# Message, update and part of the shared expert of a graph layer put into one stage, with tiles ranked by their number of edge groups

**Profile.** How to read it: one execution, slowest core, us unless ns; L and a number is a source line. 1 busy time by engine, 2 the same in 40 slices (tenths; PEclk the granted TensorE clock), 3 DMA queues, 4 the chain that set the end, 5 groups by cost and what they waited for, 6 DMA issues and landing times. The chain is left out here.

```text
span 3691.9 us, 62314 instructions
## 1 busy us (share of the span) xinstructions
PE 2720.0 (74%) x14188; PEld 1984.7 (54%) x14189; DVE 1686.9 (46%) x3641; ACT 723.7 (20%) x2323; POOL 2013.9 (55%) x2166
## 2 busy tenths in 40 slices
PE   4588799990016666666666667925999999999995
PEld 3357534440003333433333334625999999999995
DVE  4469656665865555565555545630111111111111
ACT  2213112210000000000000002302343333333331
POOL 1378777776427777777777773437000244444442
PEclk8899789995557667676666666957999999999998
DMA  4200000000023333333333365456111466666555
GB/s 153 59 3 2 3 3 3 3 3 16 36 75 105 103 106 103 105 105 104 105 105 103 105 92 86 128 115 94 56 54 54 129 183 184 176 180 185 181 176 158
DMA packets 265144, 344.89 MB, mean 93 GB/s; under 512 B 128527, under 2 KB 204911, under 8 KB 264189
## 3 DMA queue, kind: packets, MB, share of 16 engines
q0 software_dynamic: 82864, 152.14, 17.9%
q1 hardware_dynamic: 164460, 182.97, 16.7%
q10 hardware_dynamic: 17792, 9.47, 1.6%
HBM read 296.94 MB, written 53.86 MB: 95 GB/s over the span
## 5 line engine op out<-in xcount | busy, mean ns | idle before, releaser
L1166 PE MATMUL pSum<-group_weighted,group_onehot 128*128 128x264 f32 x1760 | 747.8, 577 | 508.9 <-DVE group_weighted L1137 508.9
L1101 POOL DMA_INDIRECT group_feat<-feat_rows,group_records x880 | 880.2, 1000 | 307.2 <-issue 251.0
L1166 PEld LDWEIGHTS pSum<-group_weighted,group_onehot 128*128 128x128 f32 x1760 | 445.4, 274 | 810.7 <-issue 733.1
L538 POOL DMA_INDIRECT gathered_el<-el_rows,gather_index x476 | 518.4, 1089 | 159.3 <-issue 136.5
L1701 PE MATMUL pY<-w_down,hiddenT 128*128 x2464 | 559.0, 380 | 39.1 <-ACT hiddenT L1658 39.1
L1701 PEld LDWEIGHTS pY<-w_down,hiddenT 128*128 128x128 f32 x2464 | 457.7, 191 | 95.5 <-issue 39.3
L1606 DVE TENSOR_TENSOR result_plus_bias<-pY,b_down_rows 128x256 f32<-128x256 f32 x154 | 65.4, 425 | 934.1 <-PE pY L1701 934.1
L1658 ACT ACTIVATE hiddenT<-pH,b_up 128x128 f32<-128x128 f32 x1232 | 349.1, 370 | 667.4 <-PE pH L1693 667.1
L1693 PE MATMUL pH<-tokensT,w_up_of_block 128*128 128x128 f32 x3360 | 392.4, 275 | 2.8 <-DMA w_up_of_block<-in_L_ffn_W1p 2.8
L1693 PEld LDWEIGHTS pH<-tokensT,w_up_of_block 128*128 128x128 f32 x3360 | 383.5, 192 | 3.1 <-issue 3.0
L1137 DVE TENSOR_TENSOR group_weighted<-group_feat,group_records 128x512 f32<-128x512 f32 x440 | 303.2, 689 | 160.0 <-DMA group_feat<-feat_rows,group_records 157.3
(11 more groups left out here) (344 smaller groups left out, 2919.1 us busy)
## 6 DMA issues: line engine op xcount, KB each, us to landing
w_up_of_block<-in_L_ffn_W1p SPq DMA_DIRECT2D x105, 1024.0 KB
group_feat<-feat_rows,group_records POOLq DMA_INDIRECT x880, 2.8
w_down<-in_L_ffn_W2p ACTq DMA_DIRECT2D x8, 1024.0 KB, 11.7
gathered_el<-el_rows,gather_index POOLq DMA_INDIRECT x476, 2.3
group_records<-edge_rows SPq DMA_DIRECT2D x440, 10.0 KB, 1.8
tokens<-x2n_rows SPq DMA_DIRECT2D x49, 128.0 KB, 2.1
out<-sum_rows POOLq DMA_DIRECT2D x5, 1248.0 KB, 13.5
xn<-in_x SPq DMA_DIRECT2D x4, 1536.0 KB
```

The lines of the kernel that those rows point to most:

```text
L538: pool.indirect_dma_start(got[:, b, c, :], None, k.el_d[:, :], IndexOn(ap=idx[:, b, c:c + 1], axis=0)).then_inc(g_land[b], 16)
L1101: pool.indirect_dma_start(feat[:, u, j, :], None, k.feat_d[:, :], IndexOn(ap=rec[:, u, at:at + 1].bitcast(I32), axis=0)).then_inc(feat_in[ ...
L1166: last = nc.tensor.matmul(ps[u][:, 0:GF], oh[:, u, j, :], wt[:, u, j, :], start=j == 0, stop=j == GJ - 1)
```

**Timings so far.**

- median of 3 runs: 3688.35 us (3685.59 to 3722.87)
- profiled execution: 3693.65 us, span 3691.9 us
- busy: PE, weight load, DVE, ACT, POOL: 2720.0, 1984.7, 1686.9, 723.7, 2013.9 us
- mean granted TensorE clock: 0.819 of full speed

**Computes.**

```python
xn = _layernorm(x)
# graph attention
h = xn @ W_lin + b_lin
feat = (h @ W_gat).reshape(N, 8, 32)
el, er = sum(feat * attn_l, -1), sum(feat * attn_r, -1)
e = leaky_relu(el[src] + er[dst], 0.2)
e = exp(e - segment_max(e, dst)[dst])
a = e / segment_sum(e, dst)[dst]
out = segment_sum(feat[src] * a[:, :, None], dst).reshape(N, 256) + gat_bias
gnn = h + leaky_relu(out, 0.01)
# mixing: query times one 256 x 256 matrix made from all nodes
x = x + gnn + einsum("nd,de->ne", query, bn)
# experts
z = _layernorm(x)
shared = gelu(z @ W1s + b1s) @ W2s + b2s
routed = sum over the 2 best of 8 experts of weight * (gelu(z @ W1p[e] + b1p[e]) @ W2p[e] + b2p[e])
return x + shared + routed
```

**Patch.** The message and the update become one stage that also does 28 of the 49 shared-expert tiles. One iteration takes 9 groups of 256 edges (18 indirect DMAs, in three batches of 6), the update of the tile two iterations back, and parts of the shared expert for the tiles three to five iterations back; it runs 52 iterations. A tile needs its groups to have come by its turn, so tiles are put in the order of their number of groups, by a sorting in the scan stage, and the tables and stores follow that order. The products of the update that don't depend on the messages, with x and the bias, are made in the scan stage on TensorE and ScalarE and stored to memory; the new stage loads them. What GpSimd did in the update is done by VectorE. One-hot matrices are made by one instruction for 6 columns, and weighed features likewise. The weights of the shared expert are loaded at the start of the new stage and those of the routed experts in its first six iterations. The expert stage has 21 shared tiles left and 105 routed blocks, 126 in all; it still scatters the 98 slot columns during its shared tiles, and takes them up after 16 of these, where it was after 36.

```diff
-NG = E // GE + NT
-NG += -NG % 8
+PER = 9
+BATCH = 3
+COLS_B = BATCH * GJ
+NG = PER * NT
...
+LATE = 21
+EARLY = NT - LATE
+NB = LATE + NRB
...
+            def load_x_tile(t):
+                rows = LAST if t == NT - 1 else P
+                act.dma_start(xs[:rows, t % XB, :], ins["x"][t * P:t * P + rows, :]).then_inc(x_ld[t % XB], 16)
+            for t in range(XB):
+                load_x_tile(t)
+            for t in range(NT):
+                b, rows = t % 2, LAST if t == NT - 1 else P
+                act.wait_ge(b_mm, t + 1)
+                if t + XB < NT:
+                    load_x_tile(t + XB)
+                if t > 1:
+                    act.wait_ge(b_st[b], 16 * (t // 2))
+                nc.scalar.activation(bst[:rows, b, :], pu[b][:rows, 0:D], ACT.Copy).then_inc(b_cp, 1)
+                act.wait_ge(b_cp, t + 1)
+                act.dma_start(k.base_d[t * P:t * P + rows, :], bst[:rows, b, :]).then_inc(b_st[b], 16)
...
+            def base_tiles(a, z):
+                for t in range(a, z):
+                    b, rows = t % 2, LAST if t == NT - 1 else P
+                    if t > 1:
+                        pe.wait_ge(b_cp, t - 1)
+                    for c in range(DK):
+                        nc.tensor.matmul(pu[b][:rows, 0:D], k.xnT[:, c, t * P:t * P + rows], k.w_lin[:, c, :], start=c == 0, stop=False)
+                    nc.tensor.matmul(pu[b][:rows, 0:D], k.ones[0:1, 0:rows], k.cb[0:1, :], start=False, stop=False)
+                    pe.wait_ge(x_ld[t % XB], 16 * (t // XB + 1))
+                    nc.tensor.matmul(pu[b][:rows, 0:D], k.ident[:rows, :rows], xs[:rows, t % XB, :], start=False, stop=True).then_inc(b_mm, 1)
...
+            base_tiles(4, 20)
             turn(0, k.ident)
+            base_tiles(20, 26)
             turn_back(0)
             turn(1, flip)
+            base_tiles(26, 34)
             turn_back(1)
             pe.wait_ge(given[1], 3)
             nc.tensor.matmul(pc[1][1][:, 0:H], flip[:, :], carry_r[:, :], start=True, stop=True).then_inc(turned[1], 1)
+            base_tiles(34, NT)
             turn(2, k.ident)
             turn_back(2)
...
-def message(k):
...
-def update(k):
...
+STAGES = dict(sums=(0, 0, NT), next_records=(-1, 1, NT), last_sums=(1, 0, NT), base=(1, 0, NT), update=(2, 0, NT), update_late=(2, EARLY + 2, NT),
+              turn=(3, 0, NT), late=(3, EARLY, NT), up=(3, 0, EARLY), down=(4, 0, EARLY), result=(5, 0, EARLY), store=(6, 0, EARLY))
+ITERATIONS = NT + 3
+class Place:
+    def __init__(self, s, b, i, lag):
+        self.t, self.b = s - lag, (b - lag) % 2
+        self.i = i + (b - lag - self.b) // 2
+        self.fixed = isinstance(self.t, int)
+        self.first = self.fixed and self.t < 2
+        self.rows = LAST if self.fixed and self.t == NT - 1 else P
+def timetable(eng, body):
+    def on(i):
+        return {n: lag for n, (lag, a, z) in STAGES.items() if a <= i - lag < z}
+    def like(i):
+        return tuple(on(i)), any(i - lag == NT - 1 for lag in on(i).values())
+    def run(s, b, i, at):
+        places = {n: Place(s, b, i, lag) for n, lag in at.items()}
+        body(places.get, s)
+    s = 0
+    while s < ITERATIONS:
+        z = s
+        while s % 2 == 0 and z < ITERATIONS and like(z) == like(s) and not like(s)[1]:
+            z += 1
+        z -= (z - s) % 2
+        if z - s >= 4:
+            with eng.Fori(s // 2, z // 2) as i:
+                for b in range(2):
+                    run(2 * i + b, b, i, on(s))
+            s = z
+        else:
+            run(s, s % 2, s // 2, on(s))
+            s += 1
+def flow(k):
...
+        @block.gpsimd
+        def _(pool):
+            def body(at, s):
+                p = at("sums")
+                if not p:
+                    return
+                for q in range(BATCH):
+                    if q == 0:
+                        pool.wait_ge(rec_in[p.b], 16 * PER * (p.i + 1))
+                        settle(pool, k.passed)
+                    pool.wait_ge(made, 3 * p.t + q + 1)
+                    settle(pool, k.passed)
+                    for n in range(COLS_B):
+                        c = n % GJ * R + H + 1
+                        pool.indirect_dma_start(feat[:, q, n, :], None, k.feat_d[:, :],
+                                                IndexOn(ap=rec[:, p.b, BATCH * q + n // GJ, c:c + 1].bitcast(I32), axis=0)).then_inc(feat_in[q], 16)
+            timetable(pool, body)
+        @block.scalar
+        def _(act):
+            load_weights(k, act, (X,))
+            def weights(p, q):
+                act.wait_ge(mm_done, 3 * (3 * p.t + q + 1))
+                nc.scalar.activation(wt[:, (p.b + q) % 2, :, D:GF], rec[:, p.b, BATCH * q:BATCH * (q + 1), :].rearrange(
+                    "p g (j r) -> p (g j) r", j=GJ)[:, :, 0:H], ACT.Copy).then_inc(ex_done, 1)
+            def gelu(p, j):
+                act.wait_ge(up, CU + 2 * p.t + j + 1)
+                act.wait_ge(dn, p.t + 1)
+                for c in range(4 * j, 4 * j + 4):
+                    last = nc.scalar.activation(ht[:, p.b, c * P:(c + 1) * P], ph[j][:, c % 4 * P:(c % 4 + 1) * P],
+                                                ACT.Gelu, bias=k.b_up[:, X:X + 1, c])
+                last.then_inc(gl, 1)
+            def body(at, s):
+                p = at("turn")
+                if p:
+                    act.wait_ge(tr_done, p.t + 1 + C2)
+                    act.wait_ge(lg_mm, p.t + 1)
+                    act.wait_ge(up, 2 * p.t + 2 if at("up") else CU + 2 * EARLY)
+                    nc.scalar.activation(x2t[:, p.b, :, 0:p.rows], pt[:, 0:DK * P].rearrange("p (k n) -> p k n", k=DK)[:, :, 0:p.rows],
+                                         ACT.Copy).then_inc(x2t_done, 1)
+                if at("sums"):
+                    weights(at("sums"), 1)
+                p = at("turn")
+                if p:
+                    act.wait_ge(lg_mm, p.t + 1 + C2)
+                    nc.scalar.activation(k.logits[:p.rows, ds(p.t, 1), :], pl[:p.rows, :].unsqueeze(1), ACT.Copy).then_inc(lg_done, 1)
+                p = at("update")
+                if p:
+                    act.wait_ge(mv_done, p.t + 1)
+                    nc.scalar.activation(sd[:p.rows, p.b, :], mv[:p.rows, p.b, 1:2], ACT.Sqrt, bias=k.eps[:p.rows, :]).then_inc(sd_done, 1)
+                if at("up"):
+                    gelu(at("up"), 0)
+                if at("sums"):
+                    weights(at("sums"), 2)
+                p = at("next_records")
+                if p:
+                    act.wait_ge(rec_in[p.b], 16 * PER * (p.i + 1))
+                    weights(p, 0)
+                if at("up"):
+                    gelu(at("up"), 1)
+                if isinstance(s, int) and s < len(LOADS):
+                    load_weights(k, act, LOADS[s])
+            LOADS = ((0,), (1, 2), (3,), (4,), (5, 6), (7,))
...
+            def weigh(p, q):
+                n, r = 3 * p.t + q, (p.b + q) % 2
+                dve.wait_ge(mm_done, 3 * (n + 1))
+                dve.tensor_tensor(oh[:, r, :, :], k.iota[:, :].unsqueeze(1).broadcast_to([P, COLS_B, P]),
+                                  rel[:, p.b, BATCH * q:BATCH * (q + 1), :].rearrange("p g j -> p (g j)").unsqueeze(2).broadcast_to([P, COLS_B, P]),
+                                  ALU.is_equal)
+                dve.wait_ge(feat_in[q], 16 * COLS_B * (p.t + 1))
+                dve.tensor_tensor(wt[:, r, :, 0:D].rearrange("p n (h c) -> p n h c", h=H),
+                                  feat[:, q, :, :].rearrange("p n (h c) -> p n h c", h=H),
+                                  rec[:, p.b, BATCH * q:BATCH * (q + 1), :].rearrange("p g (j r) -> p (g j) r", j=GJ)[:, :, 0:H].unsqueeze(3).broadcast_to([P, COLS_B, H, HD]),
+                                  ALU.mult).then_inc(made, 1)
+            def add(p, q):
+                for u in range(BATCH):
+                    tile[u] = dve.value_load(tabs[0:1, ds(TABLE + PER * p.t + BATCH * q + u, 1)], min_val=0, max_val=NT - 1)
+                for u in range(BATCH):
+                    g = PER * p.t + BATCH * q + u
+                    dve.wait_ge(mm_done, g + 1 + CM)
+                    dve.wait_ge(sum_done, g + CS)
+                    dve.tensor_tensor(agg[:, ds(tile[u], 1), :], agg[:, ds(tile[u], 1), :],
+                                      ps[u][:, 0:GF].unsqueeze(1), ALU.add).then_inc(sum_done, 1)
+            def residual(p):
+                rows, link = p.rows, Chain(dve, own, LINKS * p.t)
+                x2 = agg[:rows, ds(p.t, 1), 0:D].rearrange("p a d -> p (a d)")
+                dve.wait_ge(sum_done, below(PER * (p.t + 2), NG) + CS)
+                link(dve.tensor_scalar(s1[:rows, :], agg[:rows, ds(p.t, 1), D:GF].rearrange("p a h -> p (a h)"), 1.0e-30, None, ALU.max))
+                link(dve.reciprocal(s1[:rows, :], s1[:rows, :]))
+                link(dve.tensor_tensor(g1[:rows, :].rearrange("p (h c) -> p h c", h=H), agg[:rows, ds(p.t, 1), 0:D].rearrange("p a (h c) -> p (a h) c", h=H),
```

(162 more changed lines are left out.)

504 lines of the change are left out of this document (232 added, 272 removed).

**After the run.** The kernel now needs 7.4% less time.

The changed kernel takes 3429.09 us (median of 4 runs, 3415.50 to 3432.63) beside 3693.22 us for the kernel before (median of 4 runs, one more than the three shown with its profile), which is 264 us less. The ratio of the mean times is 0.9264, with a 95% interval of 0.9206 to 0.9322. The profiled execution took 3415.50 us, with a span of 3413.7 us, which is 278.2 us shorter than the span before.

What follows compares the result with a forecast made beforehand. GpSimd's 882 gathers were taken to bound the new stage at about 1150 us. Terms summed to 3688 - 433 + 15 + 25 + 20 + 75 = 3390 us; with part of the coupling hidden, 3365 us, range 3260 to 3470.

Steps and rivals of the forecast that it cites:

- GpSimd's gathers stay the floor of the new stage: Message stage: GpSimd bounds it at 1.30 us a gather; 882 gathers instead of 880 keep the floor at about 1150 us.
- The update and the weight load leave the path: 230 us, less 25 us for head and tail: Update about 165 us with filling and barrier, routed weight load 65 us saved; new stage's head and tail give back 25.
- 28 shared tiles at 7.25 us leave the expert stage: 203 us: Expert stage: 28 shared tiles of 7.25 us move into the new stage, taking 203 us off the path.
- The scan gets 15 us longer: Scan stage: sorting and base products, mostly under VectorE's scans, add 15 us.
- Scattering the 98 slots outlasts the fewer shared tiles by 20 us: Expert stage: scatter of 98 slots, 127 us at 1.30 us each, with what follows outlasts 16 shared tiles (116 us).
- The engines wait on one another in the new stage, 75 us, some of it hidden: New stage: VectorE's adds wait for TensorE, three PSUM banks; 26 us per full iteration, 23.5 others; prefetched gathers hide part.
- The slower outcome that the forecast named: New stage: TensorE near 0.6 clock, alternating with VectorE, 33 us for each of 49 adds; about 3740 us; slower given 0.02.

**Why the prediction held, and where two of its terms were wrong.**

The kernel became faster because work left the path. In the trace the time from the last gather of source features to the first shared-expert result fell by 196.6 us, as the update of the nodes now runs beside the gathers and the weights of the routed experts are loaded there too; the expert stage has 28 tiles less and became 203.3 us shorter. What was given back is 15.4 us before the first gather and 106.2 us in the gathers themselves. The sum is the 278 us by which the profiled span is shorter; the medians differ by 264 us, from 3693.22 to 3429.09. The forecast of 3365 us, between 3260 and 3470, was 64 us too low. Two misses of opposite sign lie in that: the gathers lost 56 us more than the sum had put down for the new stage, and a loss of 20 us at the scattering of slots didn't come. That they partly cancel is luck.

*GpSimd's gathers stay the floor of the new stage.* They did, but the floor was put at about 1150 us, 882 gathers at 1.30 us, and they took 1270 us. GpSimd waited for a free buffer for 17.3 us in one place, and almost all else between two gathers was issue at 0.30 us.

*The update and the weight load leave the path: 230 us, less 25 us for head and tail.* The two terms made 205 us together and measured 196.6. With the weights loaded at the start of the expert stage again, and nothing else changed, the kernel took 3473.3 us, 44 us more by the medians, and in its trace the expert stage gave its first result 56 us later after the last gather; 65 us was forecast. The other 141 us are put down to the update by subtraction; it wasn't put back alone.

*28 shared tiles at 7.25 us leave the expert stage: 203 us.* It measured 203.3. With 26 of them put back the one run took 3598.3 us, where the profiled run of the changed kernel took 3415.5; the expert tiles took 188 us longer and the gathers' stretch was 13 us shorter. They weren't quite free in the new stage, but nearly.

*The scan gets 15 us longer.* It measured 15.4 up to the first gather. That the two agree so closely is chance: in five more traces with the same code up to there the first gather came 12 to 32 us later than in the kernel before, and sorting, base products and the moved load weren't told apart.

*Scattering the 98 slots outlasts the fewer shared tiles by 20 us.* That term was wrong. The price of the scatter was right, 124.7 us where 127 was forecast, but TensorE waited only 1.4 us at that place: the scattering began 19 us before the first tile did, at 2435.06 and 2454.08 us, and 16 tiles covered it.

*The engines wait on one another in the new stage, 75 us, some of it hidden.* This step failed. A loss of that kind was in the sum at about 50 us, and 106 us were lost, but not by that mechanism: apart from the one wait of 17.3 us GpSimd didn't wait for VectorE or TensorE between its gathers, and its idle time between the first and the last gather was about 285 us in both kernels. It was held inside the gathers. The new code weighs six columns of features (multiplies them by their attention weights) in one VectorE instruction of 1536 elements and 1.76 us, where there was one of 512 elements and 0.69 us per two columns. A gather that started during a weighing ended some 0.83 us after that weighing, with a duration of up to 2.5 us instead of 0.95. The mean gather rose from 1.000 to 1.118 us, and 106 us more of GpSimd's busy time is the whole growth of the stretch. The forecast took the pace of a gather over from the kernel before, without seeing that this pace already held some 0.04 us of the same wait (mean 1.000, median 0.957 us), and that a longer instruction holds each gather that it meets longer: 154 gathers fell into a weighing (VectorE was running one 0.1 us after the gather began), fewer than the 169 before, and lost 117 us instead of 38. The one-hot matrices, now made for six columns by one instruction of 0.95 us, added 23 us in the same way. An iteration (18 gathers) with shared tiles was forecast at 26 us and took 25.8, which is luck: without shared tiles 23.5 was forecast, and it took 25.2, as this hold doesn't need TensorE.

The runs bear this out. With the weighing cut into three instructions of 512 elements the kernel took 3336.6 us, 92.5 us less than the changed kernel, with a mean gather of 1.018 us and a stretch of 1184 us, although VectorE then worked 22 us more on it. With six of 256 elements it took 3325.8 us and the mean was 1.007 us. With the one-hot matrices cut in three and the weighing left whole, so with as many VectorE instructions as in the first of these, the gathers stayed at 1.112 us and the kernel at 3404.7 us, whose interval overlaps that of the changed kernel. A fuller stage isn't the cause: with 2 shared tiles instead of 28 in it the mean gather was still 1.104 us.

The Trainium skill, on its page "SBUF — State Buffer", section "Who interferes with whom", states that a VectorE instruction with two inputs in SBUF contends with a GpSimd instruction that reads SBUF. The trace agrees: the weighing has two SBUF inputs and the gather reads its column of indices from SBUF, while 74 gathers that fell into an add of 0.43 us with one operand in PSUM were not lengthened at all. 12 gathers that fell into an add of the same length with both operands in SBUF were 0.16 us longer on average. Whether the index read or another part of the gather is what waits wasn't tried.

The slower outcome that the forecast named, TensorE near a granted clock of 0.6 and taking turns with VectorE for 33 us an iteration, didn't come: with the shared tiles in it, the stage ran at a granted clock of 0.89 of full speed and TensorE was busy for 446 of 600 us. The 3740 us given for that outcome don't follow from its terms either: 3688 us less 433, with 60 us of other losses and 470 us for the slower iterations, make 3785. In the row of the kernel before, the clock of the message stage was 0.67, and no row shows the 33 us.

**What to carry to other kernels.**

Joining several VectorE instructions into one saves their starts, here 22 us of VectorE's time beside the same work in three pieces. But where GpSimd's gathers set the pace beside it, a long instruction with both inputs in SBUF holds each gather that it meets longer; here the joined one cost some 90 us, and cutting it again gave them back. When a busy time per instruction grows while its median stays, look at the longest ones and at what the neighbouring engine ran when they started, before putting the loss down to waits between stages. Work moved under an engine that sets the pace anyway can pay nearly its full price in the stage that it leaves: 26 tiles of 7.25 us, 188 us together, cost about 13 us in their new place.

**What the runs showed of the hardware.**

A held gather ends a fixed time after the VectorE instruction that held it: 0.82 to 0.84 us, in all 15 gathers between 1300 and 1420 us of the changed kernel that took over 1.3 us (14 of them held by the weighing, one by the one-hot instruction). So nearly all of its ordinary 0.95 us comes after the wait. A gather already under way when the weighing starts isn't lengthened: the one that started at 1500.51 us, 0.47 us before a weighing, took 0.95 us.

The loss grows faster than the length of the instruction. Over the whole stretch, gathers that fell into a weighing of 0.69 us in the kernel before were 0.23 us longer on average, those that fell into a one-hot instruction of 0.95 us in the changed kernel 0.35 us, and those that fell into its weighing of 1.76 us 0.76 us.

Three weighings in a row held a gather far less than one long one: with the weighing cut in three, 81 of the 459 gathers between 1300 and 1900 us began within a run of three and were 0.07 us longer on average, beside 0.81 us for those that fell into the whole one. Part of that is where they happened to begin: 46 of the 81 began within 0.02 us of the start of the third piece, and such gathers took their ordinary time. Single pieces of the same length had cost 0.23 us in the kernel before. So the gain need not come from the length alone; what sets the moment at which a gather begins wasn't tried.
